# Turning the row maxima ahead of the shifted scores in two softmax attentions

## The edit

In both attentions TensorE issues the product that turns the maxima of the batch ahead (`turn_max`) before the shifted scores instead of after them, and ScalarE copies the turned maxima before the first exponential instead of between the two. No waits are added or removed, and each keeps its instruction.

```diff
@@ self-attention, scalar
-        exps(c, 0)
         b = c + 1
         if there(b):
             act.wait_ge(mT_done, b + 1)
             if b >= 2:
                 act.wait_ge(mrow_in[b % 2], 16 * (b // 2))
             nc.scalar.copy(mT[:, b % 2, :], s1[0:UH, 0, 0:P]).then_inc(mT_out, 1)
+        exps(c, 0)
         exps(c, 1)
@@ self-attention, tensor
+        turn_max(c + 1)
         shifted(c)
-        turn_max(c + 1)
         values(c - 1)
@@ cross-attention, tensor
+        turn_max(turned(c))
         shifted(c)
-        turn_max(turned(c))
         values(c - 1)
         scores(c + 3, c)
```

## The program it belongs to

```python
def _L0_attn_ref(...):                      # 16 heads of 16, one key/value head
    scores = einsum('bqhd,bkd->bhqk', q, k) / HEAD_DIM ** 0.5
    scores = where(causal, -inf, scores)
    out = einsum('bhqk,bkd->bqhd', softmax(scores), v)
...
def _L0_xattn_ref(...):                     # 32 heads of 8, no mask
    w = softmax(einsum('bqhd,bkhd->bhqk', rope(q), rope(k)) * scale)
    attn = einsum('bhqk,bkhd->bqhd', w, v)
...
x = x + _L0_attn_ref(_layernorm(x), ...)
x = x + _L0_xattn_ref(_layernorm(x), ctx, pos, pos, ...)
x = x + _L0_ffn_ref(_layernorm(x), ...)
```

## Baseline

| | before |
|---|---|
| time, median of 3 runs | 738.05 us (737.42 to 744.85) |
| time of the profiled execution | 732.41 us, span 730.6 us |
| granted TensorE clock, mean | 0.958 |
| busy over the span | PE 91%, PEld 70%, DVE 52%, ACT 39%, POOL 45% |
| PE busy, 60 to 100 us (self-attention) | 40.00 of 40 us, clock 1.00 |
| PE busy, 140 to 170 us (both) | 25.18 of 30 us, clock 0.83 |
| PE busy, 200 to 240, 240 to 280, 280 to 320 us (cross-attention) | 38.41, 38.77, 38.58 of 40 us, clock 1.00 |
| reduction of maxima on DVE, 128x1024 (L718, L719) | 1224 and 1214 ns |
| first or second exponential on ACT (L736) | 1020 ns |

### One profiled run, no edit

The page is one execution under the profiler, slowest core; times in us unless marked ns, Lnnn a source line. Parts: engine busy times, 40 slices in busy tenths (PEclk is TensorE's granted clock), DMA queues, the critical chain, the costliest instruction groups (busy, mean ns, idle before and its releaser), DMA issues. The chain is left out here.

```text
span 730.6 us, 18365 instructions
## 1 busy us (share of the span) xinstructions
PE 668.4 (91%) x6839; PEld 511.6 (70%) x6839; DVE 379.7 (52%) x814; ACT 287.1 (39%) x646; POOL 326.4 (45%) x421
## 2 busy tenths in 40 slices
PE   4799999876899999999875899899999999999997
PEld 4677777545787878787752588667777777777885
DVE  3566654436466666665417899643222222222678
ACT  1455555431244444444533622133433333333321
POOL 2357644343112121211004532567777777776332
PEclk9999999989699999999976999999999999999999
DMA  7000000001121111111006891133333333332871
GB/s 211 14 14 10 10 10 14 14 16 26 21 35 29 34 29 33 30 33 25 11 2 205 220 253 33 32 93 102 106 104 101 102 107 103 102 102 88 286 254 43
DMA packets 49556, 55.85 MB, mean 76 GB/s; under 512 B 8462, under 2 KB 43776, under 8 KB 49472
## 3 DMA queue, kind: packets, MB, share of 16 engines
q1 hardware_dynamic: 39124, 33.16, 17.0%
q0 software_dynamic: 7584, 20.72, 8.9%
q10 hardware_dynamic: 2764, 0.80, 0.5%
HBM read 34.34 MB, written 14.55 MB: 67 GB/s over the span
## 5 line engine op out<-in xcount | busy, mean ns | idle before, releaser
L1555 PE MATMUL s<-wx,routed_out 128*128 x316 | 109.4, 469 | 0.3 <-issue 0.3
L1405 DVE TENSOR_TENSOR routed_out<-s,routed_out 128x176 f32<-128x176 f32 x79 | 27.0, 342 | 142.3 <-ACT routed_out L1252 142.1
L736 ACT ACTIVATE b_pt<-s 128x1024 f32<-128x1024 f32 x64 | 63.5, 1020 | 76.4 <-PE s L788 76.4
L1193 POOL DMA_INDIRECT slot_rows<-stage,dest x79 | 78.1, 989 | 28.9 <-issue 19.8
L1166 POOL DMA_INDIRECT routed_in<-normed_rows,token x79 | 77.2, 977 | 24.0 <-issue 20.6
L1574 PE MATMUL last<-wx,routed_out 88*128 x316 | 81.5, 380 | 0.6 <-DVE routed_out L1410 0.6
L718 DVE TENSOR_REDUCE b_mx<-s 128x8 f32<-128x1024 f32 x32 | 39.2, 1224 | 70.8 <-PE s L833 70.8
L1555 PEld LDWEIGHTS s<-wx,routed_out 128*128 128x128 f32 x316 | 54.8, 193 | 18.2 <-issue 1.7
L1174 POOL TENSOR_TENSOR h_full<-h_full,silu_gate 128x512 f32<-128x512 f32 (+1 forms) x24 | 34.8, 1450 | 69.4 <-ACT h_full L1233 69.4
L1574 PEld LDWEIGHTS last<-wx,routed_out 88*128 88x128 f32 x316 | 53.6, 190 | 5.6 <-issue 1.4
L1258 ACT COPY stage<-last 128x256 f32<-128x256 f32 x79 | 29.4, 372 | 61.5 <-PE last L1574 61.5
(11 more groups left out here) (271 smaller groups left out, 1387.7 us busy)
## 6 DMA issues: line engine op xcount, KB each, us to landing
wx<-slot_rows SPq DMA_DIRECT2D x16, 512.0 KB, 8.8
b_qk<-b_rot SPq DMA_DIRECT2D x128, 32.0 KB
wx<-in_w_gate SPq DMA_DIRECT2D x4, 528.0 KB
wx<-in_w_up SPq DMA_DIRECT2D x4, 528.0 KB
wx<-in_w_down SPq DMA_DIRECT2D x4, 528.0 KB
x_sb<-in_x SPq DMA_DIRECT2D x4, 512.0 KB, 6.4
normed_rows<-stage SPq DMA_DIRECT2D x4, 512.0 KB, 3.6
out<-x_sb SPq DMA_DIRECT2D x16, 128.0 KB, 3.5
```

The costliest lines, as they stand in the source:

```text
L736: nc.scalar.activation(pt[:, c % 2, u].rearrange("p h q -> p (h q)"), s2[:, u].rearrange("p a n -> p (a n)"), ACT.Exp, scale=HD_B ** -0.5) ...
L1193: nc.gpsimd.indirect_dma_start(out=slot_rows[:, :], out_offset=bass.IndirectOffsetOnAxis(ap=dest[:, n:n + 1].bitcast(U32), axis=0), in_=ys ...
L1555: last = nc.tensor.matmul(s2[:, n % 2, 0, 0:2 * FE], xT[:, n % 2, P * k:P * k + P], wx[:, bass.ds(e, 1), 2 * FE * k:2 * FE * k + 2 * FE].r ...
```

## Forecast, written ahead of the run

TensorE was taken as the bound through both attentions. The terms 3 + 1.5 + 1.5 = 6 us, a little of it lost in waits that are there anyway, led to 743.3 us, with a range of 738 to 748.

## Measured

The edit cost 1.7% of the run time.

The changed kernel took 753.46 us (median of 4 runs, 749.57 to 754.6), the kernel before 738.62 us beside it. The ratio is 1.0173, with a 95% interval of 1.012 to 1.0226. Each ratio in this document compares the fast runs of two kernels, made side by side, so it isn't the quotient of their medians, which are of all runs. The profiled execution took 749.57 us, with a span of 747.8 us: 17.2 us more than the span of before. That is more than the 14.8 us between the medians, as the profiled execution of the kernel before (732.41 us) was quicker than any of its four timed runs.

What follows compares the result with a forecast made beforehand.

Steps and rivals of the forecast that it cites:

- The last steps of cross-attention: Cross-attention's last steps, without projections between: the turn, needing the second reduction, holds the shifted scores up to 1 us, twice; 1.5 us counted.
- The steady steps of cross-attention: Cross-attention steps with a turn: no longer hidden under the exponential, it adds 0.17 us in 16 steps, about 3 us.
- The exponential's wait: Before the next first pass of scores: with the turn in front, the 2.40 us distance of unturned steps, including 0.22 us waiting.
- the 0.42 us: The turn's length put in front of the shifted scores: 0.42 + 2.40 = 2.82 us from turn to scores, against 2.65.
- The forecast of no slowdown at all: Rival: after full-array products the turn costs TensorE almost nothing, scores stop waiting for the maxima's copy; 736.5 us, no separate chance.
- Self-attention: Seven later self-attention steps: the distance to the next first pass grows from 2.51 to some 2.75 us, in all 1 to 2 us.

## Review

### Why the prediction was wrong

**The main cause.** The kernel became 1.7% slower because the granted clock of TensorE stayed at its lower level for 58 us at the end of cross-attention. It fell behind a pause of 1.06 us: the turn, now in front of the shifted scores, waits for the second reduction of the maxima, where the shifted scores needed the first only. The stretch from there to the experts took 59.48 us instead of 45.89, so 13.6 of the 17.2 us between the two spans; the later step itself accounts for 1.5 of them, the clock for the other 12.1. Three runs show it, the first and the third made beside 741.77 us of the kernel before, the second beside 744.14. With the old order put back in the last steps alone the kernel took 737.4 us (ratio 0.9932). With the pause alone put into the kernel before, by one number in a wait, it took 754.64 us (ratio 1.0201). With the pause kept but filled with useless products it took 743.71 us (ratio 0.9983), though the turn came just as late. In all, the stretch took 59.48 to 59.85 us in the four traces with the pause, 42.90 to 45.89 in the three without it, and 50.18 in the one with the pause filled.

**The last steps of cross-attention.** The prediction saw that the turn would hold the shifted scores there by up to 1 us, twice, and counted 1.5 us. The mechanism and the length of the first wait were right (1.06 us). The step that failed is the price: a pause was counted at its own length, and no term stood for the granted clock, though between 140 and 170 us of the kernel before it was already 0.83. Measured was 13.6 us in place of 1.5. At the upper level the second pause would have come as well, in step 29: with the gaps filled, the turn there still waited 0.17 us behind a microsecond of useless work. At the lower level TensorE's work was slow enough to hide it.

**The steady steps of cross-attention.** The prediction put 0.17 us on each of 16 turned steps, 3 us in all, since the turn no longer hides under the exponential. Measured: 120.73 against 120.90 us over 20 steps, nothing. The exponential's wait did appear, as forecast: 0.22 us in front of the scores, and 1.31 us instead of 1.13 from the values to them. But the turn in front cost less than the 0.42 us that were put on it. It adds 0.22 us: from the last projection to the shifted scores are 344.08 - 343.54 = 0.54 us after, and 339.50 - 339.18 = 0.32 us before. The 0.42 was its price between shifted scores and values. Taken out there and paid at 0.22 in front, with 0.18 more from the values to the scores, the sum is -0.02 us. The mis-sized term is the turn's length, taken over from another place in the order of the products. The forecast of no slowdown at all, given as the rival, came near for these steps: behind the full-array projections the turn is cheap, though not free.

**Self-attention.** Forecast were 1 to 2 us from seven late steps at about 0.25 us: from the turn to the next first pass 2.75 us, a figure worked out from no row, in place of 2.51 from the shifted scores. The 2.75 came out (117.80 - 115.07 = 2.73), but the turn also starts sooner behind the last projection than the shifted scores did (0.36 instead of 0.44 us). So these steps cost 0.14 us each, and the earlier ones gained 0.10 us each. With the change in self-attention alone the kernel took 738.65 us, ratio 0.9964 (0.9905 to 1.0023).

**The rest.** 3.4 us between cross steps 0 and 4 came with a stretch at the lower level at 204 to 211 us (clock 0.52, before 1.00). The changed kernel, measured a second time, had no such stretch, and with the kernel before and one longer wait far behind it, so with the same instructions up to there, those steps took 29.58 us instead of 26.73. So the 3.4 us belong to the spread of the runs, and so may the 1.2 us ahead of step 0, which came at 185.50 and at 190.50 us in these two.

**What the lower level cost.** A pause of 1.06 us was followed by a granted clock of 0.50. The page "TensorE: Matmul & The Clock Gate" of the Trainium skill, in its section "A second HAM failure mode: psum-queue depth-cycling", tells of a kernel in which frequent brief idle moments between groups of matmuls, and not a wait for DMA, made the clock swing between its two levels. The trace agrees that short pauses can do it. From 357 to 415 us the clock was 0.82 before and 0.50 after, so about 37 us more were spent at the lower level, and the trace shows 12.1 us for it. The same page of the Trainium skill, in "HAM oscillation — how this bites in real kernels", prices throttled time at half its length, which would make an estimate of 18.6 us. The measurement decides: part of the lower level lies under waits for other engines, such as the 5.67 us for VectorE ahead of the expert stage, which are as long in the kernel before.

### What to carry to other kernels

Moving an instruction ahead of another makes the second wait for all that the first needs; look for the steps in which that wait is not covered, the last ones above all, where the filling work has run out. On a busy TensorE price a new pause not by its length alone, but read in the trace whether the granted clock holds behind such pauses: here 1.1 us of idle time cost 12 us more at the lower level, and useless products in the gap won most of that back (50.18 us instead of 59.48 from there to the experts). What a small matmul costs depends on what stands before and behind it, so measure it at the place to which it moves.

### What was not expected of the hardware

The lower level outlasted its cause by far. In the four traces with the pause (the changed kernel twice, the new order in the last steps alone, and the longer wait alone) it held for 58 us, with TensorE busy for 46.80 to 47.09 us of them. In the kernel before it held for some 20 us in all at the end of the attention, from 372.5 to 379.5 and from 383.0 to 396.5 us, read in stretches of half a microsecond.

Not every pause of a microsecond does this. With the old order put back in the last steps, the clock survived waits of 1.14 and 1.52 us there, and the lower level came only at 384.5 us. And in six of the traces the shifted scores of cross step 2 wait 0.97 or 0.98 us for the first reduction, with the upper level in front of that wait; in four of them it held, in two it fell. The changed kernel fell to 0.52 for 7 us in one trace and kept 1.00 in the other. The kernel before kept 1.00:

```profile
200.15 1.17 PE L788 MATMUL s<-b_qk 9*128 9x128 f32 x32 [0.97 <-DVE b_mx L718]
202.55 1.17 PE L833 MATMUL s<-b_qk 8*128 8x128 f32 x32 [0.21 <-ACT b_pt L736]
```

The same instructions, in the kernel whose only edit is the longer wait in steps 27 and 29, lost it:

```profile
205.06 1.17 PE L788 MATMUL s<-b_qk 9*128 9x128 f32 x32 [0.98 <-DVE b_mx L718]
207.46 2.09 PE L833 MATMUL s<-b_qk 8*128 8x128 f32 x32
```

So the pause alone doesn't decide, neither by its length nor by the instructions around it, although the one in step 27 was followed by the lower level in four traces of four. The kernel before varies as well: over 25 runs beside the experiments it took 732.65 to 748.74 us, with a mean granted clock of 0.958 to 0.924. What decides between these cases stays open.
